# Storing the second layer's key parts once in device memory, and loading them with a repeated read

## The chip, the cores and the metric

The kernel runs on one core of one Trainium2 chip. The metric is the device time of one execution in microseconds; three runs of the kernel before gave a median of 814.97 us (814.81 to 814.98). Besides TensorE (PE), VectorE (DVE), ScalarE (ACT) and GpSimd (POOL) the core has SyncE (SP), which in this kernel issues every data transfer, one after the other, on one queue.

## The reference

Two cross-attention layers follow each other on `x` (8 batches, 256 queries, 160 channels). Both read the same context (8, 512, 256), whose first 77 rows are "text" and the other 435 "image". Each layer has 20 heads of 8 channels:

```
q = x @ Wq;  k_text = text @ Wk;  v_text = text @ Wv;  ip_k = ip @ Wk_ip;  ip_v = ip @ Wv_ip
text_out = softmax(q_h k_text_h * scale) @ v_text_h
scores   = q_h ip_k_h * scale
# layer 0 alone: a semantic term, the same for all heads, is added to the image scores,
# and the image probabilities are multiplied by a mask over the queries
x = (text_out + ip_out) @ Wout + bout + x
```

Layer 1 has no semantic term and no mask. Its keys depend on the context alone, so they can be made ahead, together with those of layer 0; its queries depend on layer 0's output.

## The kernel before, in words

**Parts.** Scores are made by bf16 matmuls that keep float32 accuracy: a key matrix and a query matrix are each split into three bf16 parts (high, middle, low), and one matmul with a contraction of 72 rows multiplies every key part with every query part (3 x 3 pairs x 8 channels of a head). For that, row (j, i, d) of the tile `ks` holds key part i, and row (j, i, d) of `qs` holds query part j, so the keys' 24 rows (i, d) must stand three times in `ks`, once for each j. The kernel before gets this by storing the parts three times in device memory: `k_stack[layer, b, j, i, channel, key]`, j being the copy. The load of a group is then a plain one of 72 rows.

**Preparation.** The first part of the program makes, batch after batch (8 of them), the keys, queries, values and the semantic terms. Four units, `k0`, `krem`, `q` and `k1`, are split into parts: ACT writes the high part, DVE the rest and the middle part, POOL (line 474) the low part. `k0` and `k1` are 128 of the 160 key channels of layer 0 and layer 1, `krem` holds the remaining 32 channels of both layers, `q` the queries of layer 0. SP then stores each unit (`store_batch`, lines 330 to 358) and counts the landings in `unit_stored`; before it writes the high part of a unit for the next batch, ACT (`high_part`, line 878 is where it writes) waits until the unit's stores of the batch before have landed. After the units SP stores three semantic tensors (`sem_q_dram`, `sem_k_dram`, `sem_k32_dram`). From batch 5 on, SP also begins to load what the main part needs first (`load_kq`, `load_sem_q`, `load_sem_k`).

**Main part.** 16 items (layer 0, batches 0 to 7, then layer 1, batches 0 to 7) of five groups of four heads. For each group PE first makes the scores with queries on the rows (`by_query`, line 699), DVE takes their maxima (lines 1065 to 1076), POOL splits the maxima in three parts, PE turns them (line 769), ACT copies them as `mrow` (line 946), and SP writes `mrow` by a transfer into 24 more rows of `qs` (`m_rows`, line 376). Only then can PE make the scores with keys on the rows (`by_key`, line 728) for that group; ACT takes the exponentials, and PE multiplies with the values (line 746). PE works on `by_query` of group g + 2 while it does `by_key` of group g.

**SP's order in the main part.** In group g of an item SP issues `m_rows` for group g + 1 as soon as ACT has written it, then, without a further wait in the steady state, `load_kq` (line 361 for `ks`, line 363 for `qs`) for group g - 1 of the next item (in group 0: for group 4 of the same item). In group 3 it then stores the output of the item before and loads the residual; in group 4 of the items 1 to 8 it stores the parts of layer 1's queries six times (lines 450 and 452). All of it is written out by hand, in program order.

Of the kernel before, what the change touches and what calls it, by code (L numbers as in the profile page):

```python
# [21 lines left out]
B, S, C, CD, L, T = 8, 256, 160, 256, 512, 77  # L22
H = 20
D = C // H
SCALE = float(D) ** -0.5
SEM_SCALE = 0.5
P = 128
LAYERS = 2
ITEMS = LAYERS * B
HG = 4  # L30
# [3 lines left out]
PARTS = 3  # L34
STACK = PARTS * PARTS * D
# [43 lines left out]
def build(nc, x, xT, ctxT, mask, wk_text, wk_ip, wv_text, wv_ip, wq, wo, bo,  # L79
          ident, key_kind, value_ones, first_rows, out):  # L80

    k_stack = nc.dram_tensor("k_stack", (LAYERS, B, PARTS, PARTS, D * H, L), BF16, kind="Internal").ap()
# [5 lines left out]
    CT = C - P  # L88

    with ExitStack() as ctx:  # L90
        def sb(name, shape, dt=F32):
            return ctx.enter_context(nc.sbuf_tensor(name, shape, dt))

        def sem(name):
            return ctx.enter_context(nc.semaphore(name))
# [24 lines left out]
        ks = sb("ks", [P, NG, HG, L], BF16)  # L120
# [27 lines left out]
        UNITS = ["k0", "krem", "q", "k1"]  # L148
# [56 lines left out]
        act_prep = Signal(sem("act_prep"), 18)  # L205
        dve_prep = Signal(sem("dve_prep"), 17)
        split_done = Signal(sem("split_done"), len(UNITS))
        unit_stored = [Signal(sem(f"stored_{u}"), k, 16) for u, k in zip(UNITS, (3, 6, 6, 3))]
        sem_k_stored = Signal(sem("sem_k_stored"), 1, 16)
        sem_q_stored = Signal(sem("sem_q_stored"), 1, 16)  # L210
        sem_k32_stored = Signal(sem("sem_k32_stored"), 1, 16)
# [2 lines left out]
        kq_in = [Signal(sem(f"kq_in{g}"), 2, 16) for g in range(NG)]  # L214
# [82 lines left out]
        def _(sp):  # L297
# [3 lines left out]
            def load_batch(b, slot, first=False):  # L301
                sp.dma_start(ctx_slot[slot][:, 0, :], ctxT[b, 0:P, :]).then_inc(ctx_in[slot].sem, 16)
                sp.dma_start(ctx_slot[slot][:, 1, :], ctxT[b, P:CD, :]).then_inc(ctx_in[slot].sem, 16)
                if first:
                    sp.wait_ge(x_zeroed, LAYERS)
                sp.dma_start(x_slot[slot][:, 0, :], xT[b, 0:P, :]).then_inc(x_in[slot].sem, 16)
                sp.dma_start(x_slot[slot][0:CT, 1, :], xT[b, P:C, :]).then_inc(x_in[slot].sem, 16)
# [22 lines left out]
            def store_batch(b, slot, load_next):  # L330

                for u, name in enumerate(UNITS):
                    sp.wait_ge(split_done.sem, split_done.at(b, u + 1))
                    done = unit_stored[u].sem
                    src = parts[u]
                    for r in range(PARTS):
                        if name in ("k0", "k1"):
                            dst = k_stack[int(name[1]), b, r, :, 0:P, :]
                            sp.dma_start(dst.rearrange("i c k -> c i k"), src).then_inc(done, 16)
                        elif name == "krem":  # L340
                            for layer in range(LAYERS):
                                dst = k_stack[layer, b, r, :, P:C, :]
                                sp.dma_start(dst.rearrange("i c k -> c i k"),  # L343
                                             src[layer * CT:(layer + 1) * CT]).then_inc(done, 16)
                        else:
                            dst = q_stack[0, b, :, r, 0:P, :]
                            sp.dma_start(dst.rearrange("j c k -> c j k"), src[:, :, 0:S]).then_inc(done, 16)
                            dst = q_stack[0, b, :, r, P:C, :]
                            sp.dma_start(dst.rearrange("j c k -> c j k"), src[0:CT, :, S:2 * S]).then_inc(done, 16)
                if load_next:  # L350

                    sp.wait_ge(products.sem, products.at(b, pe_job["k1"]))
                    load_batch(b + 2, slot)
                sp.wait_ge(dve_prep.sem, dve_prep.at(b, dve_job["semq1"]))
                sp.dma_start(sem_q_dram[b], sem_q_out).then_inc(sem_q_stored.sem, 16)
                sp.wait_ge(dve_prep.sem, dve_prep.at(b, dve_job["s1_low"]))
                sp.dma_start(sem_k_dram[b], sem_k_out).then_inc(sem_k_stored.sem, 16)
                sp.dma_start(sem_k32_dram[b], sem_k32_out).then_inc(sem_k32_stored.sem, 16)

            def load_kq(layer, b, g):  # L360
                sp.dma_start(ks[0:STACK, g, :, :], k_stack[layer, b].rearrange(
                    "j i (d h) k -> (j i d) h k", d=D)[:, HG * g:HG * g + HG, :]).then_inc(kq_in[g].sem, 16)
                sp.dma_start(qs[0:STACK, g, :, :], q_stack[layer, b].rearrange(
                    "j i (d h) k -> (j i d) h k", d=D)[:, HG * g:HG * g + HG, :]).then_inc(kq_in[g].sem, 16)

# [16 lines left out]
            for g in range(NG):  # L382
                sp.dma_start(vtile[:, g, :, :, :], value_ones).then_inc(kinds_in, 16)
            store_batch(0, 0, True)
            if B > 4:
                with sp.Fori(0, (B - 4) // 2) as pair:
                    store_batch(pair * 2 + 1, 1, True)
                    store_batch(pair * 2 + 2, 0, True)

            for s in (*unit_stored, sem_q_stored, sem_k32_stored, sem_k_stored):  # L390
                sp.wait_ge(s.sem, s.at(0, s.per))
            load_kq(0, 0, 0)
            load_kq(0, 0, 1)
            store_batch(B - 3, 1, True)
            load_kq(0, 0, 2)
            load_sem_q(0, 0)
            load_sem_k(0, 0)
# [816 lines left out]
```

## Time and profile before

| | |
|---|---|
| Median of three runs | 814.97 us |
| The profiled execution, device time | 813.98 us |
| Its span in the profile | 812.2 us |
| PE busy | 765.4 us (94%) |
| DVE busy | 612.8 us (75%) |
| ACT busy | 534.8 us (66%) |
| POOL busy | 357.4 us (44%) |
| Transfers: read and written, device memory | 59.80 MB, 49.96 MB |

The profiled execution's own time and its span differ by 1.8 us, which lie around the span. A busy share is an average over the whole program; the preparation takes the first fifth of it. The profile shows a transfer's issue on SP's queue ("SPq") with the time the issue took, not the time until its data has landed.

### The profile page before, as it was taken

What the parts mean: (1) busy time and instruction counts of PE and PEld (TensorE: products, weight loads), DVE (VectorE), ACT (ScalarE), POOL (GpSimd) and SP (SyncE); (2) the same over time, 40 slices, a digit from 0 to 9 for tenths busy, and PEclk for the clock granted to TensorE, in tenths of its full rate; (3) what the DMA queues carried; (4) which work ended last, traced back from release to release, by engine and by line L of the source; (5) the groups of instructions that cost most, each with busy time, mean ns of one, the idle gap of its engine ahead of it and who ended that gap; (6) DMA issues with size and microseconds to landing.
All of it is one profiled execution on the core that took longest, in us unless ns stands there. A gap on an engine that the chain in (4) does not pass through costs nothing.

```text
span 812.2 us, 18625 instructions
## 1 busy us (share of the span) xinstructions
PE 765.4 (94%) x5872; PEld 418.0 (51%) x5872; DVE 612.8 (75%) x1569; ACT 534.8 (66%) x1139; POOL 357.4 (44%) x829
## 2 busy tenths in 40 slices
PE   5999999859999999999999999899999999999996
PEld 4667667514455455545454545454544545455453
DVE  5444454469989888989989898878788887878871
ACT  2444434318788788787877788767676677766764
POOL 1222222226676676776767675723233232322321
PEclk9999999969999999999999999999999999999999
DMA  8999999973243525344435341324232232332311
GB/s 233 345 316 308 307 297 334 320 255 105 78 129 93 153 67 163 86 124 122 112 107 143 102 123 53 102 74 127 68 93 77 69 91 71 91 90 75 90 30 29
DMA packets 94348, 114.80 MB, mean 141 GB/s; under 512 B 8349, under 2 KB 73885, under 8 KB 94237
## 3 DMA queue, kind: packets, MB, share of 16 engines
q1 hardware_dynamic: 94260, 113.72, 46.6%
q8 instruction: 44, 0.72, 0.4%
q14 instruction: 44, 0.35, 0.1%
HBM read 59.80 MB, written 49.96 MB: 135 GB/s over the span
## 4 chain that ended last, share of the span: by engine, by line
PE 44%; issue 24%; POOL 11%; DVE 9%; ACT 6%; SPq 3%; DMA 1%; POOLq 0%; DVEq 0%; ACTq 0%
PE pv_bank L746 15%; PE by_key L728 12%; PE by_query L699 8%; ACT probs L933 5%; DVE fused L1073 4%; POOL probs L474 3%; POOL probs L530 2%; PE by_key L733 2%; PE pv_bank L756 2%; SPq L343 1%; DVE mx L1065 1%; PE misc L792 1%; DVE probs L1102 1%; PE misc L783 1%; DVE weighed L1086 1%
## 5 line engine op out<-in xcount | busy, mean ns | idle before, releaser
L933 ACT ACTIVATE probs<-by_key 128x512 f32<-128x512 f32 x400 | 219.1, 588 | 57.9 <-PE by_key L728 49.0
L728 PE MATMUL by_key<-qs,ks 120*128 120x256 bf16 x1280 | 230.7, 276 | 16.4 <-DMA qs<-mrow 5.8
L699 PE MATMUL by_query<-ks,qs 96*128 96x512 bf16 x640 | 211.6, 386 | 7.6 <-DVE mx L1073 6.9
L933 ACT ACTIVATE probs<-probs 128x512 f32<-128x512 f32 x240 | 142.0, 623 | 53.4 <-DVE probs L1102 43.3
L728 PEld LDWEIGHTS by_key<-qs,ks 120*128 120x128 bf16 x1280 | 95.2, 98 | 153.8 <-issue 73.9
L746 PE MATMUL pv_bank<-probs,vtile 128*32 128x256 f32 x2560 | 171.1, 385 | 0.8 <-ACT probs L933 0.8
L1076 DVE TENSOR_REDUCE mx<-by_query 128x2 f32<-128x870 f32 x160 | 169.0, 1056 | 0.0
L517 POOL TENSOR_TENSOR weighed<-weighed,mask_sb 128x64 f32<-128x64 f32 x80 | 23.4, 292 | 246.1 <-DVE weighed L1086 246.1
L1065 DVE TENSOR_REDUCE mx<-by_query 128x2 f32<-128x154 f32 x320 | 100.7, 315 | 25.9 <-PE by_query L699 21.7
L746 PEld LDWEIGHTS pv_bank<-probs,vtile 128*32 128x32 f32 x2560 | 67.1, 109 | 85.9 <-issue 32.7
L1073 DVE CUSTOM_DVE_ANT_0 fused<-by_query,ctx_sb 128x435 bf16<-128x435 f32 x160 | 92.0, 605 | 0.0
L474 POOL TENSOR_TENSOR probs<-probs 128x512 bf16<-128x512 f32 x32 | 37.0, 1155 | 123.9 <-DVE probs L1029 123.9
L1073 DVE CUSTOM_DVE_ANT_0 fused<-by_query,sem_q 128x435 bf16<-128x435 f32 x144 | 82.8, 605 | 0.0
L699 PEld LDWEIGHTS by_query<-ks,qs 96*128 96x128 bf16 x640 | 60.1, 98 | 37.3 <-DVE mx L1073 16.6
L530 POOL TENSOR_TENSOR probs<-probs,sem_k 128x512 f32<-128x512 f32 x60 | 75.6, 1273 | 6.0 <-ACT probs L940 5.9
L530 POOL TENSOR_TENSOR probs<-probs,wv_sb 128x512 f32<-128x512 f32 x60 | 75.7, 1276 | 0.0
L940 ACT ACTIVATE probs<-by_key 128x512 f32<-128x512 f32 x120 | 69.5, 579 | 8.5 <-PE by_key L728 8.4
L1025 DVE TENSOR_TENSOR probs<-by_query,probs 128x512 f32<-128x512 f32 x32 | 22.1, 691 | 66.0 <-ACT probs L878 55.9
L951 ACT ACTIVATE sums<-pv_bank 128x256 f32<-128x256 f32 x80 | 30.7, 384 | 42.2 <-PE pv_bank L746 42.1
L733 PE MATMUL by_key<-sem_k,id_r 128*128 128x512 f32 x160 | 57.5, 440 | 0.0
L1102 DVE TENSOR_TENSOR probs<-by_key,wv_sb 128x512 f32<-128x512 f32 x60 | 39.5, 687 | 15.9 <-PE by_key L728 15.7
L1083 DVE RECIPROCAL inv<-pv_bank 128x16 f32<-128x16 f32 x80 | 20.4, 255 | 41.0 <-PE pv_bank L756 41.0
(117 smaller groups left out, 942.7 us busy)
## 6 DMA issues: line engine op xcount, KB each, us to landing
ks<-k_stack SPq DMA_DIRECT2D x80, 288.0 KB
k_stack<-probs SPq DMA_DIRECT2D x48, 384.0 KB, 4.7
qs<-q_stack SPq DMA_DIRECT2D x80, 144.0 KB
sem_k_dram<-probs SPq DMA_DIRECT2D x16, 512.0 KB, 4.6
sem_k<-sem_k_dram SPq DMA_DIRECT2D x12, 512.0 KB, 4.9
k_stack<-probs SPq DMA_DIRECT2D x48, 96.0 KB, 3.5
q_stack<-probs SPq DMA_DIRECT2D x24, 192.0 KB, 2.2
q_stack<-q_parts SPq DMA_DIRECT2D x24, 192.0 KB, 3.2
```

The source lines that it names most:

```text
L474: pool.tensor_tensor(parts[u][:, 2, :], rest[u], parts[u][:, 1, :], ALU.subtract).then_inc(split_done.sem, 1)
L530: pool.tensor_tensor(probs[:, (HG * g + j) % RING, keys], probs[:, (HG * g + j) % RING, keys], sem_k32[slot][:, keys], ALU.add).then_inc(s ...
L699: mm = pe.matmul(by_query_bank[j % 2][:, t, :], qs[0:MROW, g, j, t * P:(t + 1) * P], ks[0:MROW, g, j, :], start=True, stop=True)
L728: mm = pe.matmul(o[:, c * S:(c + 1) * S], ks[0:KROWS, g, j, k * P:(k + 1) * P], qs[0:KROWS, g, j, :], start=(not here or c == 0), stop=not ...
L733: mm = pe.matmul(o[:, :], id_r[:, :], sem_k[slot][:, p, :], start=False, stop=(p == 1), skip_group_check=True)
L746: mm = pe.matmul(pv_bank[VW * j:VW * (j + 1), 0:S], vtile[:, g, c, j, :], probs[:, (HG * g + j) % RING, c * S:(c + 1) * S], start=(c == 0) ...
L933: act.activation(place, src, ACT.Exp, scale=SCALE).then_inc(probs_ready.sem, 1)
L940: act.activation(probs[:, (HG * g + j) % RING, part * 512:(part + 1) * 512], by_key_bank[i % 2][:, :], ACT.Copy).then_inc(s_copied.sem, 1)
L1065: dve.tensor_reduce(mx[:, g, :, 0, j], scores[:, :, 0:T], AX, ALU.max)
L1073: last = dve.tensor_tensor_reduce(discard[:, f0:f0 + L - T], scores[:, t, T:L], sem_q[slot][:, t, :], 1.0, -3.0e38, ALU.add, ALU.max, mx[: ...
L1076: last = dve.tensor_reduce(mx[:, g, :, 1, j], scores[:, :, T:L], AX, ALU.max)
L1102: dve.tensor_tensor(probs[:, (HG * g + j) % RING, keys], by_key_bank[i % 2][:, :], sem_k32[slot][:, keys], ALU.add).then_inc(s_added.sem, 1)
```

## The change

Layer 1's key parts are stored once (copy 0 of `k_stack[1]`) instead of three times: `k1` by one transfer instead of three, and layer 1's share of `krem` by one instead of three. That is 2 transfers of 384 KB and 2 of 96 KB fewer for each batch, and the counts in `unit_stored` follow. Layer 0's stores stay as they were. The load of layer 1's `ks` (40 of the 80 loads) reads the 24 rows of copy 0 three times, by a source whose outermost dimension has a step of 0 and a count of 3; it writes the same 72 rows with the same 288 KB. Nothing else is changed; no wait is added or taken away, and no other engine's instructions differ.

```
-        unit_stored = [Signal(sem(f"stored_{u}"), k, 16) for u, k in zip(UNITS, (3, 6, 6, 3))]
+        unit_stored = [Signal(sem(f"stored_{u}"), k, 16) for u, k in zip(UNITS, (3, 4, 6, 1))]
...
+                    if name == "k1":
+                        sp.dma_start(k_stack[1, b, 0, :, 0:P, :].rearrange("i c k -> c i k"), src).then_inc(done, 16)
+                        continue
+                    if name == "krem":
+                        sp.dma_start(k_stack[1, b, 0, :, P:C, :].rearrange("i c k -> c i k"),
+                                     src[CT:2 * CT]).then_inc(done, 16)
                     for r in range(PARTS):
-                        if name in ("k0", "k1"):
-                            dst = k_stack[int(name[1]), b, r, :, 0:P, :]
+                        if name == "k0":
+                            dst = k_stack[0, b, r, :, 0:P, :]
                             sp.dma_start(dst.rearrange("i c k -> c i k"), src).then_inc(done, 16)
                         elif name == "krem":
-                            for layer in range(LAYERS):
-                                dst = k_stack[layer, b, r, :, P:C, :]
-                                sp.dma_start(dst.rearrange("i c k -> c i k"),
-                                             src[layer * CT:(layer + 1) * CT]).then_inc(done, 16)
+                            dst = k_stack[0, b, r, :, P:C, :]
+                            sp.dma_start(dst.rearrange("i c k -> c i k"), src[0:CT]).then_inc(done, 16)
...
             def load_kq(layer, b, g):
-                sp.dma_start(ks[0:STACK, g, :, :], k_stack[layer, b].rearrange(
-                    "j i (d h) k -> (j i d) h k", d=D)[:, HG * g:HG * g + HG, :]).then_inc(kq_in[g].sem, 16)
+                if layer == 0:
+                    sp.dma_start(ks[0:STACK, g, :, :], k_stack[0, b].rearrange(
+                        "j i (d h) k -> (j i d) h k", d=D)[:, HG * g:HG * g + HG, :]).then_inc(kq_in[g].sem, 16)
+                else:
+                    sp.dma_start(ks[0:STACK, g, :, :], k_stack[1, b, 0:1].rearrange(
+                        "a i (d h) k -> a (i d) h k", d=D)[:, :, HG * g:HG * g + HG, :].broadcast_to(
+                        (PARTS, PARTS * D, HG, L))).then_inc(kq_in[g].sem, 16)
```

SP, the stores of one batch's units in the preparation, before (the 384 KB stores are the rows of 128x3x512, the 96 KB ones those of 32x3x512):

```order
L339 DMA k_stack<-probs 128x3x512 x3
L343 DMA k_stack<-probs 32x3x512 x6
L347 DMA q_stack<-probs 128x3x256
L349 DMA q_stack<-probs 32x3x256
L347 DMA q_stack<-probs 128x3x256
L349 DMA q_stack<-probs 32x3x256
L347 DMA q_stack<-probs 128x3x256
L349 DMA q_stack<-probs 32x3x256
L339 DMA k_stack<-probs 128x3x512 x3
```

The same place on SP now:

```order
L345 DMA k_stack<-probs 128x3x512 x3
L340 DMA k_stack<-probs 32x3x512
L348 DMA k_stack<-probs 32x3x512 x3
L351 DMA q_stack<-probs 128x3x256
L353 DMA q_stack<-probs 32x3x256
L351 DMA q_stack<-probs 128x3x256
L353 DMA q_stack<-probs 32x3x256
L351 DMA q_stack<-probs 128x3x256
L353 DMA q_stack<-probs 32x3x256
L337 DMA k_stack<-probs 128x3x512
```

Four transfers are gone for each batch: two of the six small ones ahead of the queries' stores, and two of the last three large ones. The order of the rest is kept.

SP in groups 2 and 3 of an item of layer 1, before (`mrow` is the transfer that `by_key` waits for):

```order
L376 DMA qs<-mrow 24x4x256
L361 DMA ks<-k_stack 72x2048
L363 DMA qs<-q_stack 72x1024
L376 DMA qs<-mrow 24x4x256
L361 DMA ks<-k_stack 72x2048
L363 DMA qs<-q_stack 72x1024
L458 DMA out<-y_sb 128x2x160
L445 DMA res<-x_dram 128x2x160
```

And now:

```order
L385 DMA qs<-mrow 24x4x256
L369 DMA ks<-k_stack 72x1x2048
L372 DMA qs<-q_stack 72x1024
L385 DMA qs<-mrow 24x4x256
L369 DMA ks<-k_stack 72x1x2048
L372 DMA qs<-q_stack 72x1024
L467 DMA out<-y_sb 128x2x160
L454 DMA res<-x_dram 128x2x160
```

Nothing has moved. The `ks` load has another form (the destination is named with one more dimension, and its source is 3 x 24 x 2048 with a step of 0 in the first), and it still stands ahead of `qs`, of the output's store and of the next `mrow`.

## Rows read from the trace of the kernel before

**Rows 1.** Busy time by stretch: us, engines' busy time (instructions), PE clock, transfer share, GB/s.
```profile
30.00:140.00 110.00, 110.00 (x461) 75.89 (x460) 51.25 (x101) 47.37 (x119) 26.57 (x23) 1.00 0.97 314
178.10:184.50 6.40, 6.40 (x23) 3.12 (x24) 3.40 (x12) 3.03 (x7) 2.30 (x4) 0.51 0.02 5
```

**Rows 2.** Timeline of PE at the end of preparation: start us, us, what, wait before.
```profile
150.47 0.45 PE L654 MATMUL by_key<-kt,qt 128*128 128x77 f32 x2 [2.19 <-ACT qt L878]
...
162.17 1.03 PE L699 MATMUL by_query<-ks,qs 96*128 96x512 bf16 x4
...
178.09 0.61 PE L728 MATMUL by_key<-qs,ks 120*128 120x256 bf16 x2 [4.83 <-DMA qs<-mrow]
```

**Rows 3.** Timeline of ACT in the same stretch.
```profile
147.75 0.60 ACT L878 ACTIVATE probs<-by_query 128x512 bf16<-128x512 f32 x1 [4.29 <-DMA k_stack<-probs]
...
171.43 0.37 ACT L946 ACTIVATE mrow<-misc 24x256 bf16<-24x256 bf16 x1 [8.46 <-PE misc L769]
```

**Rows 4.** Timeline of SP's queue (issues) in the same stretch.
```profile
116.05 1.56 SPq L339 DMA_DIRECT2D k_stack<-probs  x3
...
174.16 1.19 SPq L376 DMA_DIRECT2D qs<-mrow  x1
```

**Rows 5.** Timeline of POOL, batch 5's first low part.
```profile
108.12 1.15 POOL L474 TENSOR_TENSOR probs<-probs 128x512 bf16<-128x512 f32 x1 [4.08 <-DVE probs L1029]
```

**Rows 6.** Timeline of DVE at the end of preparation.
```profile
163.73 0.69 DVE L1055 TENSOR_TENSOR probs<-misc,probs 128x512 f32<-128x512 f32 x1
...
180.97 0.32 DVE L1065 TENSOR_REDUCE mx<-by_query 128x2 f32<-128x154 f32 x1 [6.02 <-PE by_query L699]
```

**Rows 7.** Transfer issues of the whole program: count, KB each, us to landing.
```profile
ks<-k_stack SPq DMA_DIRECT2D x80, 288.0 KB
k_stack<-probs SPq DMA_DIRECT2D x48, 384.0 KB, 4.7
...
k_stack<-probs SPq DMA_DIRECT2D x48, 96.0 KB, 3.5
...
q_stack<-q_parts SPq DMA_DIRECT2D x24, 192.0 KB, 3.2
...
res<-x_dram SPq DMA_DIRECT2D x8, 160.0 KB, 3.7
```

**Rows 8.** Timeline of SP's queue in items 7, 8 and in a steady item of layer 1.
```profile
519.75 0.54 SPq L361 DMA_DIRECT2D ks<-k_stack  x1
...
527.03 0.82 SPq L376 DMA_DIRECT2D qs<-mrow  x1
...
557.19 0.82 SPq L376 DMA_DIRECT2D qs<-mrow  x1
558.06 0.53 SPq L361 DMA_DIRECT2D ks<-k_stack  x1
...
563.85 0.82 SPq L376 DMA_DIRECT2D qs<-mrow  x1
...
614.21 0.54 SPq L361 DMA_DIRECT2D ks<-k_stack  x1
...
620.00 0.81 SPq L376 DMA_DIRECT2D qs<-mrow  x1
```

**Rows 9.** Timeline of PE in layer 1: steady groups, then the last item.
```profile
622.82 0.68 PE L728 MATMUL by_key<-qs,ks 120*128 120x256 bf16 x4
623.34 0.60 PE L699 MATMUL by_query<-ks,qs 96*128 96x512 bf16 x2
...
795.90 0.67 PE L728 MATMUL by_key<-qs,ks 120*128 120x256 bf16 x4 [0.28 <-DMA qs<-mrow]
```

**Rows 10.** All transfers of line 376: duration ns min/median/max, first and last start.
```profile
L376 SPq DMA_DIRECT2D qs<-mrow x80: 779/817/1185, 174.2 to 793.7; - x80
```

**Rows 11.** Busy time by stretch while one layer 1 load runs, columns as in rows 1.
```profile
616.00:617.00 1.00, 1.00 (x8) 0.50 (x6) 0.90 (x4) 0.81 (x2) 0.29 (x1) 1.00 0.69 266
615.40:617.80 2.40, 2.40 (x23) 1.29 (x26) 1.76 (x5) 2.08 (x5) 0.61 (x2) 1.00 0.56 172
```

## The prediction

> **What bounds the kernel now.** I read the table of stretches first, then the waits of PE and where its timeline shows them, then what each waiting engine waited for in turn, and last SP's queue, since SP issues every transfer.
>
> From 30 to 140 us PE is busy the whole time, and so, nearly, are the transfer engines: share 0.97, 314 GB/s [rows 1]. Both are full, but PE sets the pace: in the preparation PE waits only once after its start, 2.19 us for ACT at 150.47 [rows 2]. ACT was late because it may not overwrite the high part of a unit before that unit's stores of the batch before have landed; it waited 4.29 us for a `k_stack` store [rows 3]. So by batch 6 the stores have fallen behind far enough to reach PE. The lag can be seen on SP: batch 5's first unit is complete at 108.12 + 1.15 = 109.27 [rows 5], and SP issues its stores at 116.05 [rows 4], 6.8 us late.
>
> PE leaves the preparation at 162.17. The main part needs the first row of maxima: ACT has written `mrow` at 171.43 + 0.37 = 171.80 [rows 3], but SP, still working off stores, issues the transfer only at 174.16 [rows 4], and PE's first `by_key` starts at 178.09 after 4.83 us of waiting for it [rows 2]. DVE stands still 6.02 us for the same reason [rows 6]. After that the main part is compute: in a steady group of layer 1 PE goes from one matmul to the next with no wait named [rows 9]. The transfers have room there, but two of them have a deadline: `ks`, and `mrow`.
>
> **The preparation: what is removed.** For each batch two stores of 384 KB and two of 96 KB go [rows 7]: 960 KB or 0.98 MB. The steady batches gain nothing, as PE is full there. What counts is the lag at the end. Batches 5, 6 and 7 lose 2.95 MB, at 314 GB/s 9.4 us; SP's stretch from 116.05 to 174.16 shrinks from 58.1 to 48.7 us. Even if it started no earlier it would end at 164.8; if the lag of the batches before goes too, it starts at 109.3 and ends at 158, or whenever the last result is there. The last is DVE's low semantic part, 163.73 + 0.69 = 164.4 [rows 6]. All this is before `mrow` is written, so SP will be waiting for ACT. Three pieces then go from the path:
>
> - PE's wait of 2.19 us at 150.47, since ACT finds the stores landed. `mrow` is then ready at 171.80 - 2.19 = 169.6.
> - SP's delay behind stores, 174.16 - 171.80 = 2.4 us.
> - The transfer's own delay behind 1.5 MB of semantic stores: it took 178.09 - 174.16 = 3.9 us. With an empty queue the trace shows 2.2 us: the last `mrow` was issued at 793.7 [rows 10], and PE, waiting for it, went on at 795.90 [rows 9]. So 1.7 us.
>
> Sum 6.3 us: `by_key` would start at 169.6 + 2.2 = 171.8. What is late next is PE's own `by_query` and DVE's maxima just before it, which end within a microsecond of that; DVE's idle 6.02 us shrink by 4.1 (it too started 2.2 earlier), so it still waits and the rest of the program moves forward as one.
>
> PE's clock was 0.51 from 178.10 to 184.50 [rows 1], the lower of its two levels, after PE had mostly waited. I let that stretch move along unchanged; less waiting ahead of it may shorten it, which the range takes in.
>
> **Layer 1: what the repeated read costs.** A load moves the same 288 KB. Its rows were one run of 72; now the source is 3 copies x 24 rows. The trace has no such transfer, so I bound it. Lower end: it spreads as before and costs nothing. Upper end: one transfer engine moves it all. I take the middle case, three engines with one copy each, 98.3 KB an engine, since the copies are the outermost dimension. What one engine moves: 266 GB/s at share 0.69 of 16 is 24.1 GB/s, over the whole load 172 GB/s at 0.56 is 19.2 [rows 11]. So 4.1 to 5.1 us on three engines (12 to 15 us on one).
>
> The Trainium skill (DMA: Bandwidth & Descriptors, Rules for kernel authors) speaks against this form: "a leading zero-stride broadcast of c copies confines the whole DMA to at most c engines". By it the load would keep to three engines, as in the case taken; without it nothing would be paid in layer 1 and the sum would be 2.0 us lower.
>
> Against the deadline for `ks`: a load issued at 614.21 [rows 8] is first used by the `by_query` at 623.34 [rows 9], 9.1 us later. It needs about 1.2 us until data flow (the stretch of 172 GB/s begins that long after its issue [rows 11]), 4.1 to 5.1 us, about 0.5 us for the `qs` load behind it on the same engines, and some 0.5 us to be counted: 6.3 to 7.3 us. Hidden.
>
> Against the deadline for `mrow`: issued at 620.00, needed at 622.82 [rows 8, 9], 2.8 us later, of which it needs 2.2. Slack 0.6 us. It waits behind the load on the load's engines. They are clear at 614.21 + 1.2 + 4.1 to 5.1 + 0.5 = 620.0 to 621.0; `mrow` data start at 621.2. Free, by little. With more in between:
>
> - Group 3 of eight items: the output's store and the residual's load, 160 KB each [rows 7], 20 KB an engine, at 314 / (0.97 x 16) = 20.2 GB/s [rows 1] 1.0 us. Clear at 621.0 to 622.0, so -0.2 to 0.8 us late, less 0.6 of slack: 0 to 0.2 us each; I take 0.1, 0.8 in all.
> - Item 8, group 4: six stores of query parts, 3 x (192 + 48) KB (192 from [rows 7], 48 for 32 channels against 128), 45 KB an engine, 2.3 us. Load at 558.06: clear at 566.2 to 567.2; `mrow` of 563.85 would flow at 565.05, so 1.1 to 2.1 late, less 0.6: 0.5 to 1.5; I take 1.2, as queries' stores move rows of only 512 bytes.
> - Item 7, group 4, has the same stores, load at 519.75: clear at 527.9 to 528.9, `mrow` of 527.03 flows at 528.2 [rows 8]: within the slack. Nothing.
>
> Sum 2.0 us of cost. **Total: 813.98 - 6.3 + 2.0 = 809.7 us for a profiled execution; the median of the runs shown is 1.0 us above the profiled one, so 810.7 us.** Own range 807.5 to 813.
>
> **Rivals.**
>
> A. Full width. The repeated load spreads like the old one: the 2.0 us fall away, 808.7 us. For it: rows and bytes at the destination are the same. Inside the forecast's own range, told apart only by the trace.
>
> B. Slower (the other side). Three engines must carry a load (T), `qs` (0.5) and `mrow` (0.2) once in each group, and `mrow` stands in the same line. A group lasts 563.85 - 557.19 = 6.66 us [rows 8], so from T above 5.9 us, 16.6 GB/s an engine, those three engines set layer 1's pace and each group lasts T + 0.7. At 15 GB/s T is 6.6, 0.6 us more for each of some 36 groups: 22 us, 833 us. For it: 172 GB/s over a whole load is only 19.2 an engine, the same 24 rows are read by all three at once, and the slack is thin. Against: in the middle of a load engines reach 24.1.
>
> C. One engine: T of 12 us or more, each group 6 us longer, over 1000 us. Against: nothing makes one engine do three copies.
>
> D. The preparation gives nothing because something else holds SP or ACT at its end. Then 813.98 + 2.0 + 1.0 = 817.0 us. Against: both waits name transfers. For: the order of stores is long, and `k0` and `q` stay whole.
>
> E. PE's clock stays up at the start of the main part because PE waits less. 6.4 us at 0.51 would be some 3 us shorter at most: 807.7 us.
>
> **Chances.** Forecast with A 0.70 (A alone 0.12), E 0.06, B 0.14, C 0.02, D 0.05; the remaining 0.03 are costs of 4 us or so in layer 1, which end near no change. A measurement of this kernel can tell about 0.2% (1.6 us) from no change, so faster is below 813.3. Faster 0.75, the same 0.06, slower 0.19. The range of 8 in 10 is 806.5 to 817.5: it takes in E, the forecast and D, and leaves out B and C.
>
> **What would show it.** In the preparation: no wait of PE behind ACT in the last batch; ACT's wait for a `k_stack` store gone; SP's `mrow` issued right after ACT's at about 169.6, and `by_key` at about 171.8. If that start stays past 176, D holds. In layer 1: transfer share near 3/16 for 4 to 5 us after each load instead of 0.6 for 2 us; if it is as before, A. PE's waits for `mrow` in group 4's by_key after the stores of item 8, about 1 us, and hardly elsewhere; if PE waits for `mrow` in every group and the steady distance between SP's `mrow` issues grows from 6.66 us, B. The forecast is wrong if layer 1 from 527 us on has lengthened by more than 4 us, or if the first `by_key` comes less than 4 us earlier.

## The result, and the profile after

The changed kernel takes 813.71 us (median of 11 runs, 811.05 to 814.21), the kernel before 815.3 us (11 runs, 813.58 to 816.82). The ratio is 0.9977, 95% interval 0.9969 to 0.9985: faster by 0.23%, or 1.9 us by the ratio (the two medians lie 1.6 us apart). The forecast was 4.3 us, 810.7 us for the median, with a range of 807.5 to 813; 813.71 lies above it. A second series of the same two kernels gave 0.9968 (0.9955 to 0.9981), 2.6 us. So the direction held, and of the size less than half came in the first series and 0.6 of it in the second.

The page of the kernel after (the lines on the span, the bytes and the large stores; 813.44 us is the profiled execution's own time, 811.7 its span):

```profile
span 811.7 us, 18569 instructions
...
HBM read 59.80 MB, written 42.10 MB: 126 GB/s over the span
...
k_stack<-probs SPq DMA_DIRECT2D x32, 384.0 KB, 5.1
```

Written bytes fell from 49.96 to 42.10 MB, by 7.86 MB, 0.98 MB for each of eight batches, and the 384 KB stores from 48 [rows 7] to 32. That part of the change does what it says.

**The preparation.** Busy time by stretch, columns as in [rows 1]:

```profile
30.00:140.00 110.00, 110.00 (x462) 75.91 (x461) 50.91 (x100) 47.60 (x119) 26.61 (x23) 1.00 0.86 282
```

PE was full in this stretch before and is full now; the transfer share went from 0.97 [rows 1] to 0.86. PE's timeline at the end of the preparation and the start of the main part:

```profile
148.36 0.34 PE L663 MATMUL by_key<-kt,qt 128*128 128x77 f32 x2
...
159.95 1.03 PE L708 MATMUL by_query<-ks,qs 96*128 96x512 bf16 x4
...
172.02 0.61 PE L737 MATMUL by_key<-qs,ks 120*128 120x256 bf16 x2 [0.99 <-DMA qs<-mrow]
```

SP's queue, the same stretch:

```profile
160.17 0.39 SPq L337 DMA_DIRECT2D k_stack<-probs  x1
...
162.61 0.46 SPq L362 DMA_DIRECT2D sem_k_dram<-probs  x1
169.62 0.97 SPq L385 DMA_DIRECT2D qs<-mrow  x1
```

The wait of 2.19 us at 150.47 [rows 2] is gone, PE leaves the preparation at 159.95 instead of 162.17, SP has nothing left to issue after 163.1 and sends `mrow` as soon as ACT has written it, at 169.62, and `by_key` starts at 172.02 instead of 178.09: **6.07 us earlier.** From the next group until the last item of layer 0 each `mrow` is issued 6.0 to 6.1 us earlier than before.

**Where it went.** The distance between the `mrow` issues before and after is the best account of it, called the ledger below, since there is one for each of the 80 groups. SP's queue after, the four places where the distance changes:

```profile
512.89 0.85 SPq L385 DMA_DIRECT2D qs<-mrow  x1
...
522.77 0.85 SPq L385 DMA_DIRECT2D qs<-mrow  x1
...
553.04 0.85 SPq L385 DMA_DIRECT2D qs<-mrow  x1
...
560.23 0.85 SPq L385 DMA_DIRECT2D qs<-mrow  x1
...
568.04 0.84 SPq L385 DMA_DIRECT2D qs<-mrow  x1
...
693.85 0.85 SPq L385 DMA_DIRECT2D qs<-mrow  x1
...
701.18 0.86 SPq L385 DMA_DIRECT2D qs<-mrow  x1
```

and before, those of them that are not in [rows 8]:

```profile
570.51 0.82 SPq L376 DMA_DIRECT2D qs<-mrow  x1
...
696.21 0.82 SPq L376 DMA_DIRECT2D qs<-mrow  x1
...
702.87 0.82 SPq L376 DMA_DIRECT2D qs<-mrow  x1
```

| from, to (before) | earlier by | lost |
|---|---|---|
| 518.88 to 527.03, border of the layers | 5.99, then 4.26 | 1.73 |
| 557.19 to 570.51, item 8 | 4.15, then 2.47 | 1.68 |
| 696.21 to 702.87, item 12 | 2.36, then 1.69 | 0.67 |
| last `mrow` to the end of the span | 1.69, then 0.5 | 1.2 |

(518.88 is the issue just before the first row of [rows 8].) The first three are 4.1 us, in the main part; the fourth is taken up below.

**The load itself.** Stretches of the kernel after, while the load issued at 611.85 in a group of layer 1 runs:

```profile
614.00:615.00 1.00, 1.00 (x10) 0.47 (x12) 1.00 (x3) 0.82 (x3) 0.61 (x2) 1.00 0.47 160
616.00:617.00 1.00, 1.00 (x9) 0.53 (x8) 0.68 (x2) 0.73 (x2) 0.75 (x5) 1.00 0.19 78
617.00:618.00 1.00, 0.92 (x8) 0.36 (x6) 1.00 (x2) 1.00 (x4) 0.17 (x1) 1.00 0.18 74
```

Before, the whole load went by at 172 GB/s and a share of 0.56 [rows 11]. Now, once the `qs` load that shares its time is through, a share of 0.18 to 0.19 is left, 3 of 16 engines, at 74 to 78 GB/s, and it lasts until about 618. One engine moves 25 to 26 GB/s. The rule that the prediction cites from the Trainium skill (DMA: Bandwidth & Descriptors, Rules for kernel authors) is one on the outermost dimension: a size below 16 there keeps the transfer to at most that many engines, and a leading broadcast is its example. By it the load keeps to three engines, and the trace agrees: 0.19 x 16 = 3.0.

**The border of the layers.** PE's timeline in item 7, SP's issue of the residual's load, and POOL's timeline, after:

```profile
517.65 0.82 PE L737 MATMUL by_key<-qs,ks 120*128 120x256 bf16 x4 [1.92 <-ACT probs L942]
...
518.83 1.47 PE L755 MATMUL pv_bank<-probs,vtile 128*32 128x256 f32 x16
```

```profile
507.25 0.46 SPq L454 DMA_DIRECT2D res<-x  x1
```

```profile
513.71 0.87 POOL L579 TENSOR_TENSOR res<-res,bo_sb 128x320 f32<-128x320 f32 x1 [0.54 <-DMA res<-x]
514.53 2.49 POOL L539 TENSOR_TENSOR probs<-probs,wv_sb 128x512 f32<-128x512 f32 x2
```

POOL's bias step (line 570 before, 579 now) waits 0.54 us for the residual `res`, whose load stands behind the narrow one. In layer 0, POOL also adds the semantic term to part of the scores, and here it does that right behind the bias (514.53). ACT needs those scores for its exponentials, and PE's next `by_key` needs ACT: its wait is 1.92 us. Before, POOL found the residual there and PE waited 1.34 us:

```profile
519.10 0.87 POOL L570 TENSOR_TENSOR res<-res,bo_sb 128x320 f32<-128x320 f32 x1
519.93 2.51 POOL L530 TENSOR_TENSOR probs<-probs,wv_sb 128x512 f32<-128x512 f32 x2
```

```profile
523.05 0.82 PE L728 MATMUL by_key<-qs,ks 120*128 120x256 bf16 x4 [1.34 <-ACT probs L933]
```

So 0.58 us of waiting. The other 1.15 us are what is left of the 1.73. They go with PE's clock, which was granted at half (1.2 GHz) for some 3.4 us soon after that wait, and in the kernel before not at all there. Stretches of after, then of before:

```profile
519.00:522.60 3.60, 3.60 (x27) 1.71 (x20) 1.67 (x4) 1.46 (x4) 0.96 (x5) 0.55 0.27 77
```

```profile
525.00:528.60 3.60, 3.50 (x39) 1.57 (x32) 2.85 (x5) 2.29 (x5) 0.94 (x5) 1.00 0.15 43
```

**Item 8 and item 12.** In layer 1, PE waits for `mrow` where before there was no such wait, three times (columns as in [rows 2]):

```profile
556.47 0.61 PE L737 MATMUL by_key<-qs,ks 120*128 120x256 bf16 x4 [0.44 <-DMA qs<-mrow]
...
564.28 0.61 PE L737 MATMUL by_key<-qs,ks 120*128 120x256 bf16 x4 [1.06 <-DMA qs<-mrow]
...
697.42 0.61 PE L737 MATMUL by_key<-qs,ks 120*128 120x256 bf16 x4 [0.59 <-DMA qs<-mrow]
```

All three stand behind more than the load alone: 556.47 and 697.42 follow a group 3, with the output's store and the residual's load, 564.28 follows the six query stores.

**The residual.** How long it took from issue to landing, minimum, median and maximum, before and then after:

```profile
DMA to landing us min/median/max: 2.5/3.8/5.5
```

```profile
DMA to landing us min/median/max: 2.4/5.7/6.8
```

POOL's waits in the main part, after; only 2.4 us in three waits before:

```profile
POOL res L579 <- DMA res<-x_dram: 22.6, 8, 3.9
...
POOL res L579 <- DMA res<-x: 0.5, 1, 0.5
```

In layer 1 these 22.6 us show no cost: between the steps of the ledger (items 9 to 11, and 13 to the end) about 0.1 us is lost, though POOL waits up to 3.9 us. It has no semantic term to add there. The 0.5 us of layer 0 cost.

**The end.** The last projection, after and before:

```profile
806.27 2.50 PE L801 MATMUL misc<-wo_sb,oT 128*128 128x160 f32 x8 [0.73 <-ACT oT L966]
```

```profile
807.96 1.35 PE L792 MATMUL misc<-wo_sb,oT 128*128 128x160 f32 x8 [0.73 <-ACT oT L957]
```

2.50 us against 1.35: PE's clock was at half in the one and full in the other (the shares of the stretches 806.2 to 809 and 806.2 to 809.4 were 0.50 and 1.00). PE had been mostly waiting before it in both. This takes 1.15 us from the gain in the two profiled executions. It doesn't belong to the change: a kernel without the change has it too (the last experiment).

### The profile page after: what moved, and what is told of

It reads as the page before. It is cut to its first block, busy times and chain, and to the rows that moved or that the text cites. A ratio compares the mean times of both kernels' runs of the same rounds, so it can differ in the third digit from the quotient of the medians.

```text
span 811.7 us, 18569 instructions
## 1 busy us (share of the span) xinstructions
PE 768.1 (95%) x5872; PEld 419.6 (52%) x5872; DVE 612.7 (75%) x1569; ACT 535.4 (66%) x1139; POOL 358.3 (44%) x829
## 3 DMA queue, kind: packets, MB, share of 16 engines
HBM read 59.80 MB, written 42.10 MB: 126 GB/s over the span
## 4 chain that ended last, share of the span: by engine, by line
PE 62%; issue 10%; DVE 9%; POOL 8%; ACT 6%; DMA 4%; SPq 1%; POOLq 0%; DVEq 0%; ACTq 0%
PE pv_bank L755 14%; PE by_key L737 12%; PE by_query L708 8%; PE by_query L625 6%; ACT probs L942 5%; DVE fused L1082 4%; DMA qs<-mrow 2%; POOL probs L539 2%; PE by_query L636 2%; PE by_key L742 2%; PE pv_bank L765 2%; PE by_key L679 1%; PE by_query L655 1%; PE misc L801 1%; DVE mx L1074 1%
```

## The experiments

Each was timed in interleaved rounds with the kernel before. In the table a time saved is positive.

| kernel | ratio (95% interval) | saved, us |
|---|---|---|
| changed, again | 0.9968 (0.9955 to 0.9981) | 2.6 |
| stored once, three plain loads | 0.9921 (0.9908 to 0.9934) | 6.4 |
| stored three times, repeated load | 1.0044 (1.0031 to 1.0056) | -3.6 |
| changed, residual ahead of the load | 0.9963 (0.9950 to 0.9976) | 3.0 |
| changed, query stores in two lots | 0.9966 (0.9954 to 0.9978) | 2.8 |
| changed, repeat inside | 0.9920 (0.9906 to 0.9934) | 6.5 |
| stored three times, copies apart | 1.0053 (1.0039 to 1.0067) | -4.3 |
| three plain loads, `k1` stored twice | 0.9919 (0.9906 to 0.9933) | 6.6 |
| changed, residual ahead and queries in three lots | 0.9954 (0.9941 to 0.9967) | 3.8 |
| both layers stored once, three plain loads | 0.9914 (0.9902 to 0.9927) | 7.0 |
| stored three times, three plain loads | 0.9997 (0.9988 to 1.0006) | 0.2 |

### The changed kernel again

> The changed kernel once more, beside the kernel before on one chip. Theory N (narrow load): the preparation gives 6.0 us back, the repeated load runs on three transfer engines, and what stands behind it (residual load, query stores, mrow) comes late and takes about 4 us back. Rival K (clock): the load is harmless, and the gain is eaten by dips of PE's clock that come anyway, at the layers' border and at the end. Both: 1 to 2.5 us faster than before. The trace tells whether the half-speed stretches (about 3.4 us at the border between the layers, and one in the last projection) come again.

Measured: 812.76 against 814.93 us, 2.6 us by the ratio. The dip at the border and the one in the last projection came again (PE's clock for 805 to 811 us was 0.54). The ledger has steps at the same three places: 6.3 us earlier at first, then 4.2, 2.9 and 1.5. Item 12 took 1.3 us this time, where it had taken 0.67. Both theories allow this.

### Three plain loads

```
-                    sp.dma_start(ks[0:STACK, g, :, :], k_stack[1, b, 0:1].rearrange(...).broadcast_to(...)
+                    for r in range(PARTS):
+                        sp.dma_start(ks[PARTS * D * r:PARTS * D * (r + 1), g, :, :], k_stack[1, b, 0].rearrange(
+                            "i (d h) k -> (i d) h k", d=D)[:, HG * g:HG * g + HG, :]).then_inc(kq_in[g].sem, 16)
```

(`kq_in` then counts four transfers for a group; in layer 0 SP adds two of them itself.)

> Layer 1's key parts stored once as in the changed kernel, but the 72 rows loaded by three plain transfers of 24 rows each, with no dimension of step 0. N: each runs on many engines, nothing behind it is late, so 5 to 6.2 us faster than before, and no wait of POOL for the residual of more than about 1.5 us. K: no different from the changed kernel, 1 to 2.5 us faster than before.

Measured: 808.92 against 814.93 us, 6.4 us faster. `by_key` starts at 171.33, the ledger says 6.8 us then and 6.7 us at the last `mrow`: nothing is lost on the way. The gain is a little above the 5 to 6.2 us that N gave, and POOL's longest wait for the residual, 1.8 us, a little above its 1.5. The stretch of one load, and PE at the border:

```profile
608.70:611.10 2.40, 2.40 (x23) 1.29 (x26) 1.78 (x5) 2.07 (x4) 0.61 (x2) 1.00 0.62 177
```

```profile
516.33 0.82 PE L738 MATMUL by_key<-qs,ks 120*128 120x256 bf16 x4 [1.34 <-ACT probs L943]
```

177 GB/s at 0.62, as before; the wait at the border is 1.34 us, as before, and no half-speed stretch follows. K falls: the dip at the border comes with the narrow load.

### The repeated load alone

The diff is `load_kq` of the changed kernel, put into the kernel before.

> Stores three times as before, with the repeated load in layer 1 alone. N: 3 to 5 us slower than before: about 1.7 at the border of the layers, 1.7 after the query stores of item 8, 0.7 now and then after group 3. First by_key still at about 178. K: within 1 us of before.

Measured: 3.6 us slower. `by_key` starts at 178.09, as before. In the ledger the loss is 2.1 us at the border (another 0.2 had built up before it), 1.2 in item 8, 0.1 in item 12. PE at the border and in item 8:

```profile
523.94 0.82 PE L733 MATMUL by_key<-qs,ks 120*128 120x256 bf16 x4 [2.01 <-ACT probs L938]
...
562.89 0.61 PE L733 MATMUL by_key<-qs,ks 120*128 120x256 bf16 x4 [0.42 <-DMA qs<-mrow]
...
570.21 0.61 PE L733 MATMUL by_key<-qs,ks 120*128 120x256 bf16 x4 [0.57 <-DMA qs<-mrow]
```

So the two halves of the change add up: 6.4 us gained by the stores, 3.6 lost by the load, 2.8 left, against 1.9 and 2.6 measured.

### The residual ahead of the load

```
                    if g == 3 and y_here(n):
                        store_y(...)
                    if g == 3:
                        ... sp.dma_start(res[:, :, :], ...)
                    if g >= 1 and nxt is not None:
                        ... load_kq(*nxt, g - 1)
```

(The order of the two pieces is swapped; each is as it was.)

> The changed kernel with the store of the output and the residual's load issued ahead of the ks load in group 3 instead of behind it. N: POOL gets the residual early; the cost at the border (0.6 us of waiting and the half-speed stretch after it, together 1.7) goes, the cost of item 8 (1.7) stays: 3 to 4.5 us faster than before. K: as the changed kernel, 1 to 2.5 us faster.

Measured: 3.0 us faster. The trace shows the border healed: POOL's bias starts without a wait, PE's wait is 1.36 us, and PE's clock stays up.

```profile
517.20 0.82 PE L737 MATMUL by_key<-qs,ks 120*128 120x256 bf16 x4 [1.36 <-ACT probs L942]
```

```profile
517.00:522.00 5.00, 4.65 (x44) 2.18 (x48) 3.70 (x8) 3.85 (x9) 1.79 (x8) 1.00 0.57 170
```

The ledger goes from 6.05 to 5.85 us by small steps in layer 0, loses nothing at the border, then 1.1 us in item 8, 0.7 in item 12 and 0.3 in small steps. Its last `mrow` is 3.8 us earlier, against 1.7 for the changed kernel, so 2.1 us come back in the trace; between the timed medians it is 0.9 (811.90 and 812.76), with intervals that overlap. N's number was just met, at the lower end; that the border is healed rests on the trace.

### The query stores in two lots

```
-                        for r in range(PARTS): ... q_stack[1, n - 1, :, r, ...]
+                        store_q1(n - 1, (0, 1))
+                    if g == 0 and n_has_rest(n, layer):
+                        store_q1(n - 2, (2,))
```

> The changed kernel with the six query stores spread: four behind the load of group 4, the last two behind the load of group 0 of the next item. Theory N (three engines, and what is queued behind them is late): the mrow transfer after group 4 of item 8 waits less; of the 1.7 us lost there 0.5 to 1.5 come back, the border's 1.7 stays: 2 to 3.5 us faster than before. Rival K (the clock alone): as the changed kernel.

Measured: 2.8 us faster, 812.83 us, no different from the changed kernel's 812.76 in the other series. In the trace item 8 loses 0.8 us (1.7 and 1.4 in the two profiles of the changed kernel), but item 12 then loses 1.5 (0.67 and 1.3 in those two). Inconclusive as a time; the trace shows item 8's part go down, and a loss in item 12 that is not tied to query stores, as none is near it.

### The repeat inside

```
-                        "a i (d h) k -> a (i d) h k", d=D)[...].broadcast_to((PARTS, PARTS * D, HG, L))
+                        "a i (d h) k -> (i d) a h k", d=D)[...].broadcast_to((PARTS * D, PARTS, HG, L))
```

> The changed kernel with the repeat inside: the source is 24 rows, each read three times in a row (24 x 3 x 2048, step 0 in the second dimension), so that ks has its rows in another order than qs (layer 1's scores then pair the wrong parts; times are not touched by it). If the number of engines follows the outermost count (O), 24 and 72 rows go on 12 engines again, and the gain is 5 to 6.2 us over before. If a source of step 0 is itself what makes the load slow (Z), it is as slow as the changed kernel's: 1 to 2.5 us.

In this kernel the rows of `ks` stand in another order than those of `qs`, and layer 1's result is wrong; what it leaves out is a matching order in `qs`, and only its time is of use. Measured: 6.5 us faster, a little above O's 6.2. The load, issued at 608.35, is at full width although its source has a step of 0:

```profile
609.60:612.00 2.40, 2.40 (x23) 1.29 (x26) 1.82 (x5) 2.03 (x4) 0.61 (x2) 1.00 0.61 168
```

### The copies apart

`k_stack` is given room for six copies; layer 1 stores to copies 0, 2 and 4 and loads these.

```
+    sp.dma_start(ks[0:STACK, g, :, :], k_stack[1, b, 0:2 * PARTS:2].rearrange(
+        "j i (d h) k -> j (i d) h k", d=D)[:, :, HG * g:HG * g + HG, :]).then_inc(kq_in[g].sem, 16)
```

> Stores three times as before, but layer 1's three copies lie apart in device memory, so that the plain load of 72 rows has a source of 3 x 24 x 2048 with no step of 0. O (outermost count): three engines, 3 to 5 us slower than before, loads of about 4 us. Z (step 0): loads as before, within 1 us of before.

Measured: 4.3 us slower. The load, issued at 619.24, no repeat in it:

```profile
623.00:624.00 1.00, 1.00 (x14) 0.51 (x6) 0.99 (x2) 0.35 (x1) 0.67 (x4) 1.00 0.19 78
```

78 GB/s at a share of 0.19, the same as the repeated load. Together the last two settle it: O holds, Z falls. What puts the load on three engines is the outermost count of 3, as the rule of the Trainium skill cited above has it, not the step of 0, and not that the same rows are read three times.

### `k1` stored twice

Three plain loads, and `for r in range(2)` about the store of `k1`.

> Three plain loads of 24 rows, k1 stored twice (one copy is never read), krem of layer 1 once. 0.39 MB more for each batch, 3.8 us of transfers for the last three. Theory S (the gain saturates: SP must only be done before ACT has written mrow, and has some 6 us to spare): as the one with three loads, 5 to 6.2 us faster than before. Rival P (the gain is in proportion to the bytes not stored): 60% of it, about 3.6 us.

Measured: 6.6 us faster, the same as with `k1` stored once. The gain saturates; P falls. SP was done with its last store at 162.89 + 1.10 = 163.99, still 5.0 us before `mrow` at 169.02:

```profile
162.89 1.10 SPq L363 DMA_DIRECT2D sem_k_dram<-probs  x1
169.02 9.24 SPq L387 DMA_DIRECT2D qs<-mrow  x2
```

### Residual ahead, queries in three lots

The order of the residual as above; of the query stores two are issued in group 4, two in group 0 and two in group 1 of the next item.

> The changed kernel with its narrow load kept, but with little behind it: in group 3 the output's store and the residual's load go ahead of the ks load, and of the six query stores two are issued in group 4, two in group 0 and two in group 1 of the next item. Theory Q (the loss is what is queued behind the load, not the load): nearly all of it comes back, 4.5 to 6.2 us faster than before. Rival W (a load of 4 us on three engines costs something by itself, through ks or mrow): no better than with the residual ahead alone, about 3 us faster.

Measured: 3.8 us faster, short of Q's 4.5. The border stays healed, but PE waits for `mrow` after group 3 of items 8, 12 and 13:

```profile
555.58 0.61 PE L746 MATMUL by_key<-qs,ks 120*128 120x256 bf16 x4 [0.78 <-DMA qs<-mrow]
...
695.87 0.61 PE L746 MATMUL by_key<-qs,ks 120*128 120x256 bf16 x4 [1.15 <-DMA qs<-mrow]
...
731.59 0.61 PE L746 MATMUL by_key<-qs,ks 120*128 120x256 bf16 x4 [0.89 <-DMA qs<-mrow]
```

Q as I wrote it falls: taking the query stores away doesn't bring nearly all of it back. W is not settled: this kernel gained 0.8 us over the residual ahead alone, but only as a point value, with overlapping intervals. Its profiled execution does not show that gain: at the last `mrow` its ledger stands at 2.25 us, against 3.8 with the residual ahead alone. What the three waits have in common is the group: output, residual and narrow load, one after the other, in whatever order, leave `mrow` late by more than its slack of 0.6 us in some items and not in others. Why it is these items and not those no run shows.

### Both layers stored once

`k0` and layer 0's share of `krem` are stored once too, and all 80 loads are three plain ones.

> Key parts of both layers stored once, all 80 ks loads as three plain transfers of 24 rows: another 0.98 MB for each batch that is not stored. Theory S (PE paces the preparation, and SP already waits for ACT at its end): no more than the kernel with three loads in layer 1, 5.5 to 6.8 us faster than before. Rival P (transfers still set part of the preparation): another 1 to 5 us.

Measured: 808.64 us, 7.0 us faster than before. With three loads in layer 1 alone it was 6.4 and 6.6, so S's bound of 6.8 is passed by 0.2 us, within the intervals; of P's 1 us or more, 0.4 to 0.6 came as a point value, with overlapping intervals. Its ledger stands at 5.6 us, no better than that of three loads in layer 1 alone (6.7). The transfer share from 30 to 140 us has fallen further, PE is as busy as ever:

```profile
30.00:140.00 110.00, 110.00 (x462) 75.97 (x461) 50.77 (x100) 47.76 (x120) 26.94 (x24) 1.00 0.70 233
```

### Three plain loads, stored three times

> Stores three times as before; layer 1's ks loaded by three plain transfers, one for each stored copy. Control for the form of the load: if it costs nothing, the time is that of before within 0.7 us, and all 6 us of the kernel with three loads come from the stores.

Measured: 0.2 us faster, interval -0.5 to 1.0 us: nothing that can be told from zero. Three plain loads cost nothing measurable, and the 6.4 us are the stores'. This run also bears on the last projection. Its profiled execution has a span of 814.3 us, 2.1 more than that of the kernel before, though their timed medians agree; 1.15 of it is the half-speed projection:

```profile
808.91 2.50 PE L798 MATMUL misc<-wo_sb,oT 128*128 128x160 f32 x8 [0.73 <-ACT oT L963]
```

All twelve profiles after that of the kernel before have it in whole or in part (1.64 to 2.50 us, nine of them 2.50). A usual execution of the kernel before probably has it too, as the unprofiled ones lie about 1 us above the profiled one; no profile shows it directly.

## Why the prediction was right or wrong

**The preparation: right.** 6.07 us in the trace against 6.3. PE's wait of 2.2 us and SP's 2.4 us went as worked out. The last piece was 1.5 instead of 1.7: `mrow` took 172.02 - 169.62 = 2.4 us to reach PE, not 2.2. The kernel with three plain loads, which pays nothing in layer 1, gives 6.4 us in timed runs. With `k1` stored twice 0.59 MB fewer are written for each batch instead of 0.98, and the gain is the same: it is saturated, and SP has 5 us to spare. Rival D falls.

**The number of engines and the load's time: right.** 3 engines at 25 to 26 GB/s would need 3.8 to 3.9 us, a little under the 4.1 to 5.1 of the sum. The load issued at 611.85 shares them with `qs` and is through at about 618.3, 6.4 us after its issue, where the sum had 5.8 to 6.8. No `ks` was late. Rival A falls with the share of 0.19, B with the steady distance of 6.66 us between `mrow` issues (617.63 and 624.28 after, 6.65), C with both.

**Group 3: right in size, wrong in kind.** Forecast 0.1 us in each of eight items, 0.8 in all. Measured 0.44 in item 8 and 0.6 to 0.7 in item 12, none in the others, 1.1 in all. It is a lateness that crosses the slack or not, and how far differs between executions: item 12 lost 1.3 us in the second profile of the same kernel, and 0.1 with the repeated load alone. That the size came near 0.8 is in part luck.

**Item 8, group 4: right.** 1.2 us forecast, 1.06 waited (0.61 in the second profile of the same kernel).

**Item 7, group 4: wrong, and the step that failed.** The prediction checked the transfers behind the narrow load against one deadline, `mrow`'s, and wrote "within the slack. Nothing." It measured 1.73 us. The transfer that mattered was another one in the same line, the residual's load of group 3. The prediction counted its bytes only as an obstacle to `mrow`, and never asked who waits for it. In seven of the eight items of layer 0 the load is the old wide one, and in layer 1 POOL has time; item 7 is the only place where a narrow load stands ahead of a residual that POOL needs before it adds semantic terms. Before, the residual's load was issued at 512.92, 6.2 us ahead of POOL's bias at 519.10, and such loads took 3.8 us to land in the median and 5.5 at most: there was cover, but little. Now it was issued at 507.25, and POOL could begin only at 513.71, 6.5 us later. POOL goes from the bias into the semantic term with no idle time between, so the lateness is passed on: ACT's wait for POOL grew from 0.28 to 0.86 us, and 0.54 us of POOL became 0.58 us of PE.

**The clock: the term that the sum had nothing for.** The sum let the low stretch at the start move along and had nothing for a new one. After that longer wait PE ran about 3.4 us at half clock, 1.15 us more. I had let the clock in as a rival only on the gaining side (E, and that did not come: the stretch with the low clock moved along, 172.0 to 178.4 at 0.53 instead of 178.1 to 184.5 at 0.51). The thirteen profiles divide without an exception: in the five with a narrow load and the residual behind it PE waited 1.92 to 2.04 us and the clock fell; in the eight others it waited 1.34 to 1.36 us and the clock stayed up. No run changed the length of that wait by itself, so that it is the length that tips the clock is read from this division and not shown alone. In item 12 PE waited up to 1.42 us for `mrow`, and its clock stayed up there too (1.00 from 697 to 700 us in the kernel with the query stores in two lots).

**The conversion to the median: half wrong.** I added 1.0 us, taken as how the profiled execution stood to the median. It was in good part the last projection at full clock in that one execution. The changed kernel's profiled execution, with the slow projection, is 0.3 us under its median. That did not hurt here, as the forecast was a difference and the same 1.0 us stood on both sides of it; it would have, had the spans of the two profiled executions been compared (0.5 us apart) instead of the medians.

**The sum.** The forecast was 6.3 - 2.0 = 4.3 us, and the ledger at the last `mrow` says 1.7, which agrees with the 1.9 us of the timed runs; in the second series it says 1.5, and the timed runs 2.6, so the two agree to about 1 us and no better. The 2.6 us between are: the preparation 0.2 and what it loses until the border 0.1; the border 1.7; item 8 1.68 against 1.2 + 0.1, 0.4; item 12 0.67 against 0.1, 0.6; small steps between these, 0.2; and back the other way 0.6 for the six items where group 3 cost nothing. The border alone is two thirds of it. With the small steps the cost on the way is 4.3 us. Nearest to that comes the prediction's remainder, "costs of 4 us or so in layer 1", with a chance of 0.03. Neither of the two signs that it gave for being wrong showed: the first `by_key` came 6.1 us earlier, and from 527 us on the ledger lost 2.6 us, less than 4.

## What to carry to other kernels

Before a transfer is made narrower or longer, list everything that is queued behind it, and for each its own deadline and the engine that waits; bytes in the line are both an obstacle and a victim. A transfer whose access pattern has a small outermost count (3 here) runs on that few engines, whether the dimension is a repeat or a real one: put the repeat inside (and give whatever is multiplied with it the same row order, which the kernel timed here leaves out), or issue plain transfers of more rows. Here that turns 1.9 us into 6.4. Storing once in both layers with three plain loads has the lowest median found (808.64 us), 0.2 to 0.3 us under the others with a full-width load, which the runs can't tell apart.

## What the runs showed of the hardware that I had not expected

- A source of 24 rows each read three times in a row (step 0 in the second dimension) runs at 168 GB/s and a share of 0.61, as fast as a plain load; three copies at a distance, with no repeat, run at 78 GB/s and 0.19. The outermost count is 24 in the one and 3 in the other.
- PE's clock fell to half for 3.4 us at the border after a wait of 1.92 to 2.04 us (five profiles), and stayed up after one of 1.34 to 1.36 us at the same place (eight), so that 0.6 us more of waiting went with 1.7 us lost.
- An issue of the narrow load occupies SP for 0.75 us instead of 0.54, one of 24 plain rows 0.45. The wide load with the repeat inside takes 0.81, so it is not the width.
